# Probabilities moved in pairs of tiles, and transposes after the low queries

## What was changed

The buffers of probabilities, formerly four of one tile, become two of two tiles, which lie side by side in the last two dimensions. Tiles 0 to 5 are still moved one by one, with a semaphore each. From tile 6 on one group of four DMAs moves an even tile and the odd one behind it, once the exponential of the odd one is done. In phases 0 and 2 the DMA queue no longer waits for an exponential. In the loop ScalarE makes the high queries and high keys ahead of the high probabilities. VectorE makes the low keys and the low queries ahead of the transpose, and the low probabilities come last in its step. The loads of inputs keep their sizes.

```diff
-    p_sb = sb("p_sb", [P, 4, S])
-    pb_sb = sb("pb_sb", [P, 4, C, P])
+
+    p_sb = sb("p_sb", [P, 2, C, 2, P])
+    pb_sb = sb("pb_sb", [P, 2, C, 2, P])
...
-    moved = [sem(f"moved{n}") for n in range(4)]
+    first_moved = [sem(f"first_moved{n}") for n in range(SINGLE)]
+    moved = [sem(f"moved{n}") for n in range(2)]
...
+            def move_first_probabilities(c):
+                for a in QUADRANTS:
+                    sp.dma_start(pb_sb[Q * a:Q * a + Q, c // 2 % 2, :, c % 2, :], p_sb[:, c // 2 % 2, a, c % 2, :]
+                                 ).then_inc(first_moved[c], 16)
+
             def move_probabilities(m, c):
-                if exists(m, c):
+
+                if c % 2 == 1 and exists(m, c):
+                    pair = c // 2 % 2
                     for a in QUADRANTS:
-                        sp.dma_start(pb_sb[Q * a:Q * a + Q, c % 4, :, :], p_sb[:, c % 4, P * a:P * a + P]
-                                     ).then_inc(moved[c % 4], 16)
+                        sp.dma_start(pb_sb[Q * a:Q * a + Q, pair, :, :, :].rearrange("p r t s -> p r (t s)"),
+                                     p_sb[:, pair, a, :, :].rearrange("p t s -> p (t s)")).then_inc(moved[pair], 16)
...
                 if exists(m, c - LAG_STORE):
                     reach(out_done, out_now)
 
-                if exists(m, c):
+                if c % 2 == 1 and exists(m, c):
                     reach(pT_done, pT_before)
                     reach(exp_done, exp_now)
                 move_probabilities(m, c)
...
             store(0, 1)
+            sp.wait_ge(out_done, 3)
+            store(0, 2)
 
             sp.wait_ge(vlo_done, C)
-            sp.wait_ge(out_done, 3)
-            sp.wait_ge(pT_done, 3)
-            sp.wait_ge(exp_done, 7)
-            move_probabilities(0, 6)
-            load_values(0, 2)
-            store(0, 2)
-            sp.wait_ge(klo_done, 2 * C)
-            sp.wait_ge(q_ready, 2 * C - FIRST_Q)
-            sp.wait_ge(out_done, 4)
             sp.wait_ge(pT_done, 4)
             sp.wait_ge(exp_done, 8)
             move_probabilities(0, 7)
+            load_values(0, 2)
+            sp.wait_ge(out_done, 4)
+            store(0, 3)
+            sp.wait_ge(klo_done, 2 * C)
             load_keys(0, 3)
+            sp.wait_ge(q_ready, 2 * C - FIRST_Q)
             load_bias(0, 3)
-            store(0, 3)
+            sp.wait_ge(out_done, 5)
+            store(0, 4)
             sp.wait_ge(qlo_done, 2 * C)
-            sp.wait_ge(out_done, 5)
-            sp.wait_ge(pT_done, 5)
-            sp.wait_ge(exp_done, 9)
-            move_probabilities(0, 8)
-            load_queries(0, 3)
-            store(0, 4)
-            sp.wait_ge(vlo_done, 2 * C)
-            sp.wait_ge(out_done, 6)
             sp.wait_ge(pT_done, 6)
             sp.wait_ge(exp_done, 10)
             move_probabilities(0, 9)
+            load_queries(0, 3)
             load_residual(0, 2)
+            sp.wait_ge(vlo_done, 2 * C)
             load_values(0, 3)
+            sp.wait_ge(out_done, 6)
             store(0, 5)
             run_steps(sp, step, first=OPENING_SP)
...
-                act.activation(p_sb[:, c % 4, :], ps_s[c % 4][:, :], ACT.Exp, bias=negmax[:, c % 4:c % 4 + 1],
+                act.activation(p_sb[:, c // 2 % 2, :, c % 2, :], ps_s[c % 4][:, :].rearrange("p (a s) -> p a s", s=P),
+                               ACT.Exp, bias=negmax[:, c % 4:c % 4 + 1],
                                accum_out=rowsum[:, c % 4:c % 4 + 1]).then_inc(exp_done, 1)
 
             def step(m, c):
                 exponentials(m, c)
-                high_probabilities(m, c - LAG_PT)
+                high_queries(m, c + LEAD_Q_HI)
 
                 if c % C in (1, 2):
                     high_keys(m, c + 2 + c % C)
                     high_keys(m, c + 3 + c % C)
-                high_queries(m, c + LEAD_Q_HI)
+                high_probabilities(m, c - LAG_PT)
                 if c % C < 2:
                     high_values(m, c + c % C)
...
-                wait(dve, moved[c % 4], m, 128, 64 * (c // 4 + 1))
+                if opening(m, c, SINGLE - 1):
+                    dve.wait_ge(first_moved[c], 64)
+                else:
+                    wait(dve, moved[c // 2 % 2], m, 128, 64 * ((c // 2 - 1) // 2))
                 wait(dve, plo_done, m, 8, c - 1)
                 dve.transpose(ps_pT[c % 2][:, :, :].rearrange("p c (j r) -> p r c j", r=C),
-                              pb_sb[:, c % 4, :, :].rearrange("p r (c u) -> p r c u", u=Q)).then_inc(pT_done, 1)
+                              pb_sb[:, c // 2 % 2, :, c % 2, :].rearrange("p r (c u) -> p r c u", u=Q)).then_inc(pT_done, 1)
 
             def result(m, c):
 
@@ -595,16 +604,16 @@
 
             def step(m, c):
                 maximum(m, c)
-                transpose_probabilities(m, c - LAG_PT)
 
                 if c % C > 0:
                     low_keys(m, c + C - 1)
                 if c % C == C - 1:
                     low_keys(m, c + C)
-                low_probabilities(m, c - LAG_PT)
                 low_queries(m, c + LEAD_Q_LO)
+                transpose_probabilities(m, c - LAG_PT)
                 inverse(m, c - LAG_SUM)
                 result(m, c - LAG_O)
+                low_probabilities(m, c - LAG_PT)
```

More of the change, by code:

```diff
@@ L20 @@
 FIRST = 11
+SINGLE = 6
 FIRST_Q = 2
@@ L280, in _ @@
             sp.wait_ge(exp_done, 1)
-            move_probabilities(0, 0)
+            move_first_probabilities(0)
             sp.wait_ge(exp_done, 2)
-            move_probabilities(0, 1)
+            move_first_probabilities(1)
             sp.dma_start(q_sb[:, 1, 1:, :, :].rearrange("p j n s -> p j (n s)"), x_t_rows[1, :, 1:, :]
@@ L287, in _ @@
             sp.wait_ge(exp_done, 3)
-            move_probabilities(0, 2)
+            move_first_probabilities(2)
             load(sp, x_sb[:, 0, :, :], x_p, 0, 0, x_loaded[0])
             sp.wait_ge(exp_done, 4)
-            move_probabilities(0, 3)
+            move_first_probabilities(3)
             load(sp, v_sb[:, 1, :, :], f_p, 1, 0, v_loaded[1])
@@ L297, in _ @@
             sp.wait_ge(exp_done, 5)
-            move_probabilities(0, 4)
+            move_first_probabilities(4)
             sp.wait_ge(q_ready, C - FIRST_Q)
@@ L305, in _ @@
             sp.wait_ge(exp_done, 6)
-            move_probabilities(0, 5)
+            move_first_probabilities(5)
             store(0, 0)
```

## What the kernel has to compute

```python
bias = braak_embed[braak_stages][..., None]   # one number for each row of queries
q = x + bias
attn = einsum('bsd,btd->bst', q, f)
attn = softmax(attn, axis=-1)
out = x + einsum('bst,btd->bsd', attn, f)
```

## Where the time went without the edit

| | |
|---|---|
| median of 3 runs | 709.38 us (708.51 to 710.55) |
| the profiled execution | 710.59 us |
| its span | 708.8 us |
| PE busy | 703.0 us, 99% |
| DVE, ACT, POOL busy | 525.6 (74%), 370.6 (52%), 356.9 us (50%) |
| matmul count | 3097 |
| mean maximum, low key | 685, 731 ns |
| high probabilities (median) | 588 ns |
| two high keys in a row | 1.14 us |
| move of probabilities, issue to landing (median) | 5.2 us |
| VectorE's transpose waits for the move | 9.9 us in all, 15 times |

### One profiled run, no edit

How to read it: one execution, slowest core, us unless ns; L and a number is a source line. 1 busy time by engine, 2 the same in 40 slices (tenths; PEclk the granted TensorE clock), 3 DMA queues, 4 the chain that set the end, 5 groups by cost and what they waited for, 6 DMA issues and landing times.

```text
span 708.8 us, 11765 instructions
## 1 busy us (share of the span) xinstructions
PE 703.0 (99%) x3097; PEld 580.4 (82%) x3097; DVE 525.6 (74%) x908; ACT 370.6 (52%) x770; POOL 356.9 (50%) x262
## 2 busy tenths in 40 slices
PE   8999999999999999999999999999999999999998
PEld 6788888888888888888888888888888888888887
DVE  7797687777677777778776778777677767777675
ACT  5554564455555546544555455455545654455541
POOL 2665654546644456435565454664455654546540
PEclk9999999999999999999999999999999999999999
DMA  7999999999999999999999999999999999999944
GB/s 276 299 334 325 328 298 294 324 304 315 292 282 322 308 295 283 286 279 320 328 315 306 283 307 307 299 288 301 311 305 296 289 324 286 314 285 315 294 136 179
DMA packets 116391, 209.64 MB, mean 296 GB/s; under 512 B 12940, under 2 KB 78860, under 8 KB 100504
## 3 DMA queue, kind: packets, MB, share of 16 engines
q1 hardware_dynamic: 116376, 209.47, 96.0%
HBM read 142.30 MB, written 33.55 MB: 248 GB/s over the span
## 4 chain that ended last, share of the span: by engine, by line
PE 95%; DMA 2%; SPq 1%; issue 0%; POOL 0%; ACT 0%; DVE 0%; POOLq 0%
PE ps_o L698 48%; PE ps_s L698 47%; DMA x_sb<-in_x 1%; DMA q_sb<-in_x_first 1%; SPq L191 1%; POOL q_sb L385 0%; SPq L259 0%; DVE o_sb L593 0%; SPq L262 0%; ACT q_hi L427 0%; SPq L284 0%; ACT k_hi L440 0%; SPq L286 0%; SPq L264 0%; ACT p_sb L465 0%
## 5 line engine op out<-in xcount | busy, mean ns | idle before, releaser
L392 POOL TENSOR_TENSOR v_lo<-v_sb,v_hi 128x512 fp32r<-128x512 f32 x128 | 170.1, 1349 | 321.1 <-ACT v_hi L450 321.1
L465 ACT ACTIVATE p_sb<-ps_s,negmax 128x512 f32<-128x512 f32 x128 | 88.0, 688 | 299.6 <-DVE negmax L564 299.5
L385 POOL TENSOR_TENSOR q_sb<-q_sb,bias 128x512 f32<-128x512 f32 x126 | 187.9, 1511 | 9.7 <-DVE q_lo L539 7.3
L698 PE MATMUL ps_s<-k_hi,q_hi 128*128 128x512 f32 x512 | 137.9, 390 | 0.8 <-ACT k_hi L440 0.8
L698 PE MATMUL ps_s<-k_hi,q_lo 128*128 128x512 f32 x512 | 137.7, 390 | 0.0
L698 PE MATMUL ps_o<-v_hi,pT_hi 128*128 128x512 f32 x512 | 136.6, 388 | 1.0 <-DVE o_sb L593 1.0
L564 DVE TENSOR_REDUCE negmax<-ps_s 128x1 f32<-128x512 f32 x128 | 87.7, 685 | 66.8 <-PE ps_s L698 66.8
L698 PE MATMUL ps_s<-k_lo,q_hi 128*128 128x512 f32 x512 | 137.1, 389 | 0.0
L698 PE MATMUL ps_o<-v_hi,pT_lo 128*128 128x512 f32 x512 | 136.4, 388 | 0.0
L698 PE MATMUL ps_o<-v_lo,pT_hi 128*128 128x512 f32 x512 | 136.3, 388 | 0.0
L539 DVE TENSOR_TENSOR q_lo<-q_sb,q_hi 128x512 fp32r<-128x512 f32 x128 | 102.2, 798 | 32.5 <-ACT q_hi L427 32.3
(11 more groups left out here) (41 smaller groups left out, 285.8 us busy)
## 6 DMA issues: line engine op xcount, KB each, us to landing
v_sb<-in_fside SPq DMA_DIRECT2D x32, 1024.0 KB, 9.2
pb_sb<-p_sb SPq DMA_DIRECT2D x512, 64.0 KB, 5.2
x_sb<-in_x SPq DMA_DIRECT2D x32, 1024.0 KB, 8.7
out<-o_sb SPq DMA_DIRECT2D x127, 256.0 KB, 8.8
k_sb<-in_fside_t SPq DMA_DIRECT2D x31, 1024.0 KB, 8.6
q_sb<-in_x_t SPq DMA_DIRECT2D x29, 1024.0 KB, 8.9
bias<-in_embed_rows SPq DMA_DIRECT2D x30, 256.0 KB, 7.9
q_sb<-in_x_t SPq DMA_DIRECT2D x2, 768.0 KB, 5.6
```

The source lines that it names most:

```text
L385: pool.tensor_tensor(tile, tile, rows, ALU.add).then_inc(q_ready, 1)
L392: pool.tensor_tensor(v_lo[:, half, n, :], v_sb[:, half, n, :], v_hi[:, half, n, :].bitcast(F32), ALU.subtract).then_inc(vlo_done, 1)
L465: act.activation(p_sb[:, c % 4, :], ps_s[c % 4][:, :], ACT.Exp, bias=negmax[:, c % 4:c % 4 + 1], accum_out=rowsum[:, c % 4:c % 4 + 1]).the ...
L698: last = pe.matmul(bank, lhs, rhs, start=(begins and i == 0), stop=(ends and i == len(order) - 1))
```

## Timing with the edit

Change in run time: +23.2%.

The changed kernel took 875.2 us (median of 4 runs, 872.95 to 876.81) against 709.5 us: a ratio of 1.2317, 95% interval 1.2295 to 1.2339. The profiled execution has a span of 875.0 us and a mean granted clock of 0.953, where it was 1.00.

A forecast was written before the change was run, and what follows sets the result against it. TensorE was taken as the bound, at 21.76 us for a batch of four tiles. Stalls of about 4.1 us for each of some 30 batches, 123 us, on 709.4 led to a predicted 830 us, range 785 to 860.

The forecast's parts named there:

- TensorE as the bound, and no gain from fewer moves: Mid-run: TensorE sets the pace at 21.76 us a batch; fewer moves cannot shorten that, any gain is confined to the opening.
- The loop and its two stalls: In each batch, TensorE waits for high probabilities delayed through GpSimd's bias: stalls of about 2.1 and 1.9 us.
- the price of a stall: Over the loop: about 4.1 us lost for each of some 30 batches, 123 us, added to 709.4.
- The pair in time: At VectorE's transpose: pair likely there, its exponential ending 7 us or more before, a move landing in a median 5.2 us.
- The other side: In the loop: GpSimd's additions are ready in time, TensorE's two-tile queue hides the rest, 709 us stays; within 0.3%: chance 0.05.

## Review

### Why the direction was right and the size was not

**The main cause.** The high probabilities, TensorE's weights, were put behind the query path on two engines, and this closed a loop over GpSimd: high probabilities, high values, GpSimd's two low values, its bias, the next high query, low query, transpose, high probabilities. TensorE stalls on it twice in a batch, which took it 21.76 us before, in 29 of the 32 batches. ScalarE's high query waited 132.2 us for GpSimd's bias, where it was 8.5. The kernel before with nothing but the two new orders took 874.8 us, as against 875.2 with the whole change, and pairs with the old orders 724.2. With the new orders kept and GpSimd adding its bias before the low values, the time was 738.8 us; with ScalarE making the high values before the high probabilities, 737.8. Either way the loop is cut at one link, and about 137 of the 166 us are gone.

**TensorE as the bound, and no gain from fewer moves.** Right. TensorE stays 100% busy in the loop when pairs are moved with the old orders, and that kernel is no faster than before.

**The loop and its two stalls.** The forecast was that TensorE stalls twice a batch on a series over GpSimd, 4.1 us in some 30 batches. Right in place and about right in size. The forecast had the first high probabilities 12.9 us after the batch's first scores and a stall of 2.1 us, then one of 1.9. The trace has 415.90 - 403.59 = 12.3 us and stalls of 1.73 and 2.32 us in the batch from 403 us on. The second is 0.4 us longer than forecast, and in it a low query took 1.10 us beside a bias addition of GpSimd, where 0.7 was reckoned; the forecast allowed for such slower operations without a figure. TensorE's idle time grew by 111.5 us over the run. Counted as the forecast counts, from where the next matmul would have started, each of 58 stalls is 0.16 us longer, which makes about 121 us, where 123 was forecast.

**The step that failed: the price of a stall.** The sum, 4.1 us a batch on 709.4, counted only TensorE's idle time and let its matmuls run at full speed afterwards; it had no term for the clock. In that batch the granted clock fell to 0.50 behind the second stall, for 3.4 us, and twelve matmuls took 4.42 us instead of 2.72. This happened in 24 of the 29 batches with both stalls. The mean clock of 0.953 over 875.0 us means 2 x 0.047 x 875.0 = 82 us at half speed, and so about 41 us lost; the forecast of 830 us lacks 45. The level of 1.2 GHz is one of the two states that the Trainium skill gives for TensorE (page "TensorE: Matmul & The Clock Gate", section "Part 1: The HAM clock gate"), which says that activity releases the throttle. The trace agrees: it shows 0.50 after TensorE had idled for 1.6 and then 2.2 us within 8 us, and 1.00 again once its matmuls had run without a gap from 423.90 to 427.30. Why the clock stayed at 1.00 in five batches with stalls of the same size was not tested. Where the stalls were 0.4 us or less, the clock stayed at 1.00 in the loop.

**The pair in time.** The forecast was that a moved pair is there before the transpose asks. Right in the loop: VectorE waited 4.1 us in all for moved data. But this rests on the new orders, which make the transpose ask later: with pairs and the old orders VectorE waited 90.5 us for them, which TensorE hardly felt (724.2 us in all). The forecast missed the end. With pairs and the old orders the last even tile cost TensorE a stall of 3.4 us, because its move waits for the last odd tile's exponential; the changed kernel has one of 3.1 us at its end.

**Both orders, not one.** The forecast's loop goes through both engines' orders. ScalarE's order costs time by itself: with VectorE's order alone put back in the changed kernel it still took 795.3 us, and 724.2 with both put back. With VectorE's alone put back the copy to high probabilities starts 2.1 us after its transpose, behind a high query and two high keys.

**The other side.** The rival was that GpSimd's additions are ready in time and nothing is lost. It did not come true: ScalarE waited 132.2 us for them, where it was 8.5 before.

### What to carry to other kernels

Where every engine works through its own list, follow the one operand that the bounding engine waits for through all the lists, and close the loop: an operation moved up on two engines can tie a third one, idle half the time, into the critical path. Such a loop can be cut at any link, here by one reordering on GpSimd or one on ScalarE. And price a stall of the matmul engine with what the granted clock does after it, not by its idle time alone; a deferred move in a pair also needs a look at the last pair, where nothing is left to hide it.

### What the runs showed of the hardware

The clock's fall made a quarter of the loss, about 41 of 166 us. Two waits of about 1.6 and 2.2 us, 8 us apart, brought the clock down in 24 batches of the changed kernel and left it at 1.00 in five. It fell to 0.50 during a wait of 3.38 us at the end of the run with pairs and the old orders, and right behind one of 2.82 us in the opening of the run with the bias first. In the opening of the run with the high values first, waits of 1.53, 0.91 and 2.15 us, 7 to 8 us apart, left it at 1.00. Two waits of about 0.8 to 1.3 us a batch, in the run with VectorE's order put back, left it at 1.00 from 100 to 700 us. So the length of a wait alone does not tell whether the clock falls.

VectorE's subtractions of two SBUF operands slow down beside GpSimd's operations on two SBUF operands: a low key took 0.69 us alone and 1.22 beside a bias addition, a low query 0.68 and 1.80 beside two low values. The low probabilities, one of whose operands lies in PSUM, took 0.68 us beside GpSimd too (kernel before, timeline; GpSimd's three additions run from 299.23 to 303.93 us):

```profile
300.99 0.68 DVE L539 TENSOR_TENSOR pT_lo<-ps_pT,pT_hi 128x512 fp32r<-128x512 f32 x1
301.74 1.03 DVE L539 TENSOR_TENSOR q_lo<-q_sb,q_hi 128x512 fp32r<-128x512 f32 x1
```

The Trainium skill speaks of a second SBUF read interface that VectorE's two-input operations share with GpSimd (page "VectorE: DVE Perf Modes", section "Two Vector instructions with no wait between them"). The traces agree with such a sharing; no run here isolated it.
